# An LSTM's accumulator in two banks per half, and the projection's bias moved to VectorE

### Which function is being tuned?

```python
# layer 1 (mixer): factors a1, b1, a2, b2 come from cond through a small MLP
u   = einsum('btd,bdr->btr', x, a2)
mid = gelu(x @ base_down + einsum('btr,blr->btl', u, b2))
v   = einsum('blr,btl->btr', b1, mid)
x   = x + (x + mid @ base_up.T + einsum('bkr,btr->btk', a1, v))

# layer 2 (LSTM): H = 512, four gates
xz = x @ Wx + b                       # the projection and its bias
def step(h, c, xz_t):
    ai, af, ao, ag = split(xz_t + h @ Wh, 4)
    c = sigmoid(af) * c + sigmoid(ai) * tanh(ag)
    h = sigmoid(ao) * tanh(c)
out = x + hs
```

### What does the change do?

Each half's accumulator lies in two PSUM banks, two gates (128x128) in each. All matmuls of the recurrence are half as wide and twice as many. The last ones of a half are ordered so that the first bank is finished before the second, and VectorE transposes each bank on its own signal. VectorE takes the projection out of PSUM, scales it and adds the bias in one operation, every fourth step at the step's start; ScalarE's copy and GpSimd's addition are gone, and the bias is laid out for that during the setup. The mixer has two banks instead of three, so some of its waits move. The tile of h (`hs`) is laid out with time outermost.

```diff
-        banks = [ctx.enter_context(nc.psum_tensor(f"bank{i}", [P, 512], F32)) for i in range(8)]
+        bank_pairs = [ctx.enter_context(nc.psum_tensor(f"bank{i}", [P, 2, 512], F32)) for i in range(4)]
+        banks = [bank_pairs[i // 2][:, i % 2, :] for i in range(8)]
...
-        hs = take(P, KC, NB, 2 * TB)
+        hs = take(P, 2 * TB, KC, NB)
...
-        z_bank = banks[0:2]
-        proj_bank = banks[2:4]
-        mix_bank = banks[4:7]
+        z_pair = bank_pairs[0:2]
+        proj_bank = banks[4:6]
+        mix_bank = banks[6:8]
...
-        TURN_X_AT = (4, 9, 13, 17)
+        TURN_X_AT = (5, 9, 13, 17)
...
-                def add_bias(u, buf, q):
-
-                    pool.wait_ge(ev_ok, u + 1)
-                    pool.sem_inc(pace["pool"], 1)
-                    rows = xz_ev[buf].rearrange("p (h g r) -> p h g r", h=2, g=G)
-                    nc.gpsimd.tensor_tensor(rows, rows, bias_r[:].rearrange("p (g q h r) -> p q h g r", g=G, q=KC, h=2)[:, q],
-                                            ALU.add).then_inc(biased, 1)
...
-                def recur(parity, n_half, chunks, stop=False):
-
+                def recur(parity, n_half, chunks, which=(0, 1), stop=False):
 
                     for kb in chunks:
                         for part in range(2):
-                            for q in range(KC):
-                                mm = nc.tensor.matmul(
-                                    z_bank[n_half][32 * q:32 * q + 4 * NB, 0:256], h_st[:, parity, kb, :],
-                                    wh_v[part][:, kb, :, q, 64 * n_half:64 * n_half + 64],
-                                    start=False, stop=(stop and kb == chunks[-1] and part == 1), skip_group_check=True,
-                                    tile_position=(0, 32 * q))
+                            for i in which:
+                                for q in range(KC):
+                                    mm = nc.tensor.matmul(
+                                        z_pair[n_half][32 * q:32 * q + 4 * NB, i, 0:P], h_st[:, parity, kb, :],
+                                        wh_v[part][:, kb, 2 * i:2 * i + 2, q, 64 * n_half:64 * n_half + 64],
+                                        start=False, stop=(stop and kb == chunks[-1] and part == 1), skip_group_check=True,
+                                        tile_position=(0, 32 * q))
                     return mm
+
+                def finish(parity, n_half):
+
+                    for i in range(2):
+                        recur(parity, n_half, (2, 3), (i,), stop=True).then_inc(z_ps[n_half], 1)
...
                             pe.wait_ge(h_ok[1], t + 1)
-                            recur(s % 4, 0, (2, 3), stop=True).then_inc(z_ps[0], 1)
+                            finish(s % 4, 0)
                             recur(s % 4, 1, (1,))
-                            recur(s % 4, 1, (2, 3), stop=True).then_inc(z_ps[1], 1)
+                            finish(s % 4, 1)
...
-                def take_projection(u, buf, sent):
-
-                    act.wait_ge(proj_ps, u + 1)
-                    if sent is not None:
-                        act.wait_ge(ld_seed[buf], 16 * KC * sent)
-                    nc.scalar.activation(xz_ev[buf], proj_bank[buf][:], ACT.Identity, scale=proj_s).then_inc(ev_ok, 1)
...
+                def take_projection(u, buf, q, sent):
+
+                    dve.wait_ge(proj_ps, u + 1)
+                    if sent is not None:
+                        dve.wait_ge(ld_seed[buf], 16 * KC * sent)
+                    nc.vector.scalar_tensor_tensor(
+                        out=xz_ev[buf], in0=proj_bank[buf][:], scalar=w_scale[:, 0:1],
+                        in1=bias_r[:, D * q:D * (q + 1)], op0=ALU.mult, op1=ALU.add).then_inc(ev_ok, 1)
+
                 def to_lanes(half, t):
-                    dve.wait_ge(z_ps[half], t + 1)
-                    nc.vector.transpose(zt[half][:].rearrange("p a b -> p (a b)"),
-                                        z_bank[half][:, 0:256]).then_inc(zt_ok[half], 1)
+
+                    for i in range(2):
+                        dve.wait_ge(z_ps[half], 2 * t + (i + 1))
+                        nc.vector.transpose(zt[half][:, 4 * i:4 * i + 4, :].rearrange("p a b -> p (a b)"),
+                                            z_pair[half][:, i, 0:P]).then_inc(zt_ok[half], 1)
...
+                            if s % KC == 0:
+                                ahead = KC + s // KC
+                                take_projection(n * (2 * KC) + ahead, ahead & 1, ahead % KC, n * KC + ahead // 2)
```

More of the change, by code:

```diff
@@ L113, in lowrank_mixer_then_lstm @@
         xn = take(P, 2, NB, P)
+        bias_n = xn.rearrange("p a b c -> p (a b c)")
         kept = at[0]
@@ L224, in _ @@
                 sp.dma_start(w2_sb[0], w2_v[WT - 1]).then_inc(ld_w2[0], 16)
+                sp.wait_ge(br_ok, G)
                 for m in range(2):
@@ L251, in _ @@
                 pool.wait_ge(ws_step, 7)
[L252 to L255, removed]
+                rows = bias_r[:].rearrange("p (q h g r) -> p g (q h) r", q=KC, h=2, g=G)
+                for g in range(G):
+                    nc.gpsimd.tensor_scalar(rows[:, g], bias_n[:, g * D:(g + 1) * D].rearrange("p (a r) -> p a r", a=2 * KC),
+                                            z_units[:, 0:1], 0.5 if g < 3 else 1.0, ALU.mult, ALU.mult).then_inc(br_ok, 1)
                 pool.wait_ge(wlo_ok, 2 * KC)
@@ L389, in _ @@
                     act.dma_start(b1_sb, bias1.rearrange("(c p) -> p c", p=P)).then_inc(ld_bias, 16)
-                act.dma_start(bias_r[:], b.partition_broadcast(P)).then_inc(ld_br, 16)
+                act.dma_start(bias_n, b.partition_broadcast(P)).then_inc(ld_br, 16)
                 act.dma_start(bias_u, bias2.rearrange("(w p r) -> p w r", p=P, r=R)).then_inc(ld_bias2, 16)
@@ L527, in lowrank_mixer_then_lstm @@
         ld_seed = pair("ld_seed")
-        biased = sem("biased")
         ev_ok = sem("ev_ok")
@@ L549, in lowrank_mixer_then_lstm @@
         st_y = sem("st_y")
-        z_bank = banks[0:2]
-        proj_bank = banks[2:4]
-        mix_bank = banks[4:7]
+        z_pair = bank_pairs[0:2]
+        proj_bank = banks[4:6]
+        mix_bank = banks[6:8]
         wh_v = [w[:].rearrange("p k (g q c) -> p k g q c", g=G, q=KC) for w in (wh_hi, wh_lo)]
         out_v = out.rearrange("b (m t) (q j) -> m q t b j", t=TB, q=KC)
-        x2s_t = x2s.rearrange("p c (b t) -> p (c b) t", t=TB)
-        hs_t = hs.rearrange("p c b t -> p (c b) t")
         def mix_out(i):
-            return mix_bank[i % 3]
+            return mix_bank[i % 2]
         MIX_END, YT, HEAD = 32, 8, 220
@@ L579, in lowrank_mixer_then_lstm @@
         OUT_AT = [step_after(OUT0, 2 * TERMS * (B + 1)) for B in range(KC)]
+        X2_AT = [s + (s % KC == 0) for s in OUT_AT]
         with nc.Block() as block:
@@ L603, in _ @@
                 for u in range(KC):
-                    sp.wait_ge(biased, u + 1)
+                    sp.wait_ge(ev_ok, u + 1)
                     send_rows(u, u & 1, u, 0)
@@ L612, in _ @@
                             q, c = k % KC, k // KC
-                            sp.wait_ge(biased, n * (2 * KC) + (k + 5))
+                            sp.wait_ge(ev_ok, n * (2 * KC) + (k + 5))
                             sp.sem_inc(pace["sp"], 1)
@@ L642, in y_sum @@
                         y_t.rearrange("p (b c t) -> p b c t", b=2, c=KC),
-                        hs[:, :, 2 * i:2 * i + 2, bass.ds(((n + 1) & 1) * TB, TB)].rearrange("p c b t -> p b c t"),
+                        hs[:, bass.ds(((n + 1) & 1) * TB, TB), :, 2 * i:2 * i + 2].rearrange("p t c b -> p b c t"),
                         x2s[:, bass.ds(((n + 3) & (XS - 1)) * KC, KC), :].rearrange(
@@ L651, in y_scale @@
                     nc.gpsimd.tensor_scalar(y_t, y_t, 1.0 / H_SCALE, None, ALU.mult).then_inc(y_scaled, 1)
-                def add_bias(u, buf, q):
-                    pool.wait_ge(ev_ok, u + 1)
-                    pool.sem_inc(pace["pool"], 1)
-                    rows = xz_ev[buf].rearrange("p (h g r) -> p h g r", h=2, g=G)
-                    nc.gpsimd.tensor_tensor(rows, rows, bias_r[:].rearrange("p (g q h r) -> p q h g r", g=G, q=KC, h=2)[:, q],
-                                            ALU.add).then_inc(biased, 1)
-                for u in range(KC):
-                    add_bias(u, u & 1, u)
                 pool.wait_ge(state_ok, 5)
@@ L665, in _ @@
                     for s in range(TB):
-                        if s % KC == 0:
-                            add_bias(n * (2 * KC) + (KC + s // KC), s // KC & 1, s // KC % KC)
                         if s % YT == 2:
@@ L697, in mid_term @@
                     tokens = slice(P * half, P * half + P)
-                    if half == 0 and term == 0 and lc == 2:
+                    if half == 0 and term == 0 and lc == 1:
                         pe.wait_ge(um_ok, m + 1)
-                    if half == 0 and term == 0 and lc == 3:
-                        pe.wait_ge(mid_ok, m * KC + 1)
```

(55 more changed lines are left out.)

### Where does the old version spend its time?

How to read it: one execution, slowest core, us unless ns; L and a number is a source line. 1 busy time by engine, 2 the same in 40 slices (tenths; PEclk the granted TensorE clock), 3 DMA queues, 4 the chain that set the end, 5 groups by cost and what they waited for, 6 DMA issues and landing times.

```text
span 4137.0 us, 184273 instructions
## 1 busy us (share of the span) xinstructions
PE 3877.5 (94%) x74808; PEld 2746.3 (66%) x74808; DVE 2932.9 (71%) x14934; ACT 1888.7 (46%) x8598; POOL 562.0 (14%) x541
## 2 busy tenths in 40 slices
PE   4799999999999999999999999999999999999998
PEld 1476666666666666666666666666666666666665
DVE  3267777777777777777777777777777777777776
ACT  0044444444444444444444444444444444444444
POOL 0011111111111111111111111111111111111111
PEclk7999999999999999999999999999999999999999
DMA  9511111111111111111011111111111111111111
GB/s 291 188 25 31 28 28 26 28 31 30 29 29 31 26 27 29 31 28 31 24 30 29 31 30 27 31 26 28 31 28 30 30 29 26 27 31 31 28 31 26
DMA packets 141991, 162.51 MB, mean 39 GB/s; under 512 B 26296, under 2 KB 96952, under 8 KB 140000
## 3 DMA queue, kind: packets, MB, share of 16 engines
q1 hardware_dynamic: 137808, 145.37, 13.5%
q0 software_dynamic: 608, 4.26, 0.4%
q10 hardware_dynamic: 2736, 1.12, 0.1%
HBM read 65.13 MB, written 17.30 MB: 20 GB/s over the span
## 4 chain that ended last, share of the span: by engine, by line
PE 74%; DVE 13%; ACT 7%; issue 2%; POOL 0%; ACTq 0%; DMA 0%; SPq 0%; POOLq 0%; DVEq 0%
PE bank L773 43%; PE bank L762 18%; DVE z L940 5%; PE bank L734 5%; PE bank L703 5%; DVE zt L934 4%; ACT bank L840 3%; ACT gt L854 3%; DVE arena L968 1%; DVE parts L946 1%; DVE h_st L976 1%; PE bank L708 1%; PE bank L739 1%; ACT os L859 1%; DVE gt L953 1%
## 5 line engine op out<-in xcount | busy, mean ns | idle before, releaser
L773 PE MATMUL bank<-wh_hi,h_st 128*32 128x256 f16 x32768 | 1866.2, 274 | 157.3 <-DVE h_st L976 128.4
L773 PE MATMUL bank<-wh_lo,h_st 128*32 128x256 f16 x32768 | 1856.2, 273 | 4.1 <-issue 4.1
L854 ACT ACTIVATE gt<-z 128x64 f32<-128x64 f32 x2048 | 511.4, 250 | 2029.1 <-DVE z L940 2029.1
L934 DVE STREAM_TRANSPOSE zt<-bank 128x256 f32<-128x256 f32 x2048 | 917.9, 448 | 568.4 <-PE bank L773 562.0
L762 PE MATMUL bank<-wx_m,arena 128*128 128x512 f32 x2088 | 1169.8, 644 | 0.7 <-DVE arena L926 0.7
L773 PEld LDWEIGHTS bank<-wh_hi,h_st 128*32 128x32 f16 x32768 | 870.7, 96 | 445.6 <-DVE h_st L976 346.4
L840 ACT ACTIVATE bank<-arena,turn_mask 128x256 f32<-128x256 f32 x2050 | 942.9, 460 | 2.7 <-DVE arena L999 2.7
L773 PEld LDWEIGHTS bank<-wh_lo,h_st 128*32 128x32 f16 x32768 | 879.1, 97 | 13.2
L940 DVE TENSOR_TENSOR z<-zt 128x64 f32<-128x64 f32 x2048 | 583.3, 285 | 35.2
L658 POOL TENSOR_TENSOR arena<-arena,bias_r 128x512 f32<-128x512 f32 x260 | 330.9, 1273 | 1860.1 <-ACT arena L836 1860.1
L946 DVE SCALAR_TENSOR_TENSOR parts<-gt 128x32 f32<-128x32 f32 x2048 | 393.5, 192 | 243.6 <-ACT gt L854 243.6
(11 more groups left out here) (104 smaller groups left out, 1433.3 us busy)
## 6 DMA issues: line engine op xcount, KB each, us to landing
arena<-arena SPq DMA_DIRECT2D x1040, 64.0 KB, 2.0
arena<-in_L_cond_W_dram SPq DMA_DIRECT2D x16, 2048.0 KB, 17.8
arena<-in_x_dram SPq DMA_DIRECT2D x144, 128.0 KB, 3.2
out_dram<-arena SPq DMA_DIRECT2D x264, 64.0 KB, 1.7
arena<-in_L_cond_Wh_dram SPq DMA_DIRECT2D x4, 1024.0 KB, 23.1
arena<-in_L_cond_Wx_dram POOLq DMA_DIRECT2D x4, 1024.0 KB, 21.5
bias_r<-in_L_cond_b_dram ACTq DMA_DIRECT2D x1, 1024.0 KB, 5.3
arena<-in_L_cond_W_dram SPq DMA_DIRECT2D x1, 1024.0 KB, 8.8
```

The lines of the kernel that those rows point to most:

```text
L773: mm = nc.tensor.matmul(z_bank[n_half][32 * q:32 * q + 4 * NB, 0:256], h_st[:, parity, kb, :], wh_v[part][:, kb, :, q, 64 * n_half:64 * n_ ...
L854: nc.scalar.activation(gt[half][:, 0:8, :], z[half][:], ACT.Tanh, scale=gate_s).then_inc(gt_ok[half], 1)
L934: nc.vector.transpose(zt[half][:].rearrange("p a b -> p (a b)"), z_bank[half][:, 0:256]).then_inc(zt_ok[half], 1)
```

### How fast was the old version?

| | |
|---|---|
| time, median of 3 runs | 4142.78 us (4140.92 to 4146.46) |
| the profiled execution: time | 4141.09 us |
| the profiled execution: span | 4137.0 us |
| TensorE busy (matmuls) | 3877.5 us, 94% of the span |
| VectorE busy | 2932.9 us, 71% |
| ScalarE busy | 1888.7 us, 46% |
| GpSimd busy | 562.0 us, 14% |
| chain that ended last, by engine | TensorE 74%, VectorE 13%, ScalarE 7% |
| mean granted TensorE clock | 0.992 |

### Did it help?

Slower: a run takes 7.6% more time than it did.

| | before | after |
|---|---|---|
| time, median (lowest to highest of 4 runs) | 4142.77 us (4140.92 to 4146.46) | 4459.33 us (4442.18 to 4468.34) |
| ratio to before, 95% interval | | 1.0758 (1.072 to 1.0796) |
| the profiled execution: time / span | 4141.09 / 4137.0 us | 4442.18 / 4440.4 us |

What follows compares the result with a forecast made beforehand. Two nearly equal bounds on the 1024 recurrence steps: TensorE's work and the path from accumulator to h. Gains of 133 us and about 50 us, less 40 us, plus some for nearly bound steps: 4143 - 160 = 3980 us, range 3880 to 4120.

Steps and rivals of the forecast that it cites:

- The gain from GpSimd's bias work: Every fourth recurrence step: without GpSimd's bias addition, VectorE's sums lose their excess over 220 ns, saving about 133 us.
- VectorE's projection: VectorE's substitute for the bias work: an estimated 0.65 us, falling before the transposes where VectorE waits for TensorE anyway (568 us).
- The shorter path: Accumulator to h: last transpose 128x128, not 128x256, 0.2 us less per step, perhaps a quarter let through; about 50 us.
- TensorE's charge for narrower matmuls: Recurrence matmuls, twice as many at half width: a cost of 0.04 us per step, 40 us in all.
- the other 17 us of the forecast: Recurrence steps only nearly bound: "some gain" beyond the other terms, given no size of its own in the prediction.
- halves should take about 0.06 us; I charge 0.04 us per step: Recurrence matmuls on TensorE: four wide ones took 0.12 us, so four halves about 0.06 us; 40 us charged.
- The way to the other side: Recurrence matmuls not cheaper when narrower: 0.075 us for each four, 0.5 us more a step, about 4450 us; slower 0.21.

### Why was the prediction wrong?

The change was forecast to save 160 us, and it cost 317 us. The main cause of the measured time is the supply of TensorE's instructions, a term that the forecast did not have. Twice as many recurrence matmuls, each with a weight load, are 256 instructions a step besides the step's other work. The instruction queue brings 256 in one packet, so a step needs 1.08 packets (1103 in the 1024 steps), and when TensorE was short of them they came a median of 3.8 us apart. So a step takes about 4.1 us (the mean was 4.103 us) where its work is about 3.7 us. In the changed kernel 676 gaps of over 0.15 us between recurrence matmuls add up to 337 us, and TensorE goes on 1.41 us after a packet has landed.

Cutting the recurrence matmuls of the kernel before in two, and nothing else, took it from 4143.2 to 4508.05 us, with the same gaps. Giving the changed kernel one bank per half and wide matmuls again took it to 4016.1 us, and splitting the accumulator of one half alone, 0.83 packets a step, left it at 4064.95 us with 11 gaps.

By the terms of the forecast:

- The gain from GpSimd's bias work was forecast at 133 us from the excess of VectorE's sums. With the change but without the split accumulator the kernel took 4016.1 us, 127 us less than before, and the mean sum fell from 285 to 226 ns. The steps that had carried the bias work gave the gain: 129 us, by the traces. This term was right.
- VectorE's projection was put at 0.65 us, in time that VectorE waits anyway. It took 751 ns, and with it the kernel with one bank per half waited 17.5 us for h, against 128.4 us before. The place was right, the size a little low (VectorE's idle time before the transposes took it in: it fell from 568 to 372 us, and the projection took 195 us).
- The shorter path was put at 50 us. No run shows that gain. A transpose of 128x128 took 302 ns against 448 ns for 128x256, so the last one ends at most about 0.15 us sooner and not 0.2. Once the bias work was gone, TensorE waited only 17.5 us for h in the whole run, so there was little left to gain; with one half split it waited 27.4 us, and the median step took 3.68 us against 3.66 us. TensorE's own work sets those steps. This term was too large.
- TensorE's charge for narrower matmuls was put at 0.04 us a step. In the steps of the changed kernel without a gap the recurrence takes 1.90 us (median), against 1.86 us before. This term was right for the matmuls themselves. (The 0.12 us for four wide ones included the last ones' way through the array; their starts were 0.109 us apart.)
- The three terms add up to 143 us; the other 17 us of the forecast, for steps only nearly bound by the path, show in no run: with bias work gone, the three of four steps that had none got no shorter in the mean.
- The step that failed is "halves should take about 0.06 us; I charge 0.04 us per step": true of the array, but taken as TensorE's whole cost of twice the instructions. The supply of these instructions was put at nothing, and it cost some 0.4 us a step: the mean step was 4.103 us, against 3.686 us with wide matmuls. The page of before already showed an instruction queue with 597 packets, about one in two steps; with 512 more it is one in each step, and that was not set against anything.
- The way to the other side was said to be narrow matmuls that do not get cheaper with their width, 0.075 us for four, about 4450 us. The time is near that by luck, for the mechanism is not there: four took 0.055 us. The loss comes in gaps of about 0.4 us (median), not in the pace.

The Trainium skill, "Runtime: NRT & Kernel Launch", section "Instruction fetch mechanics", says that instructions are streamed in blocks of 16 KiB, 256 instructions, and that the cost of crossing into the next block is mostly hidden. The traces agree on the block (packets of 16,384 bytes, 64 bytes an instruction) and on hidden crossings in the kernel before: 592 packets in its loop and only 7 gaps in the recurrence's matmuls (4.1 us of idle time), one at each turn of the loop of 128 steps. In the changed kernel they are not hidden, and the measurement decides.

What stays open: why the packets come 3.8 us apart when TensorE is short of them. The trace shows the order (landing, 1.41 us until TensorE goes on, 1.2 us until the next transfer begins, 1.1 us of transfer), but no run changed one of these. Nor were instructions added that are not matmuls and weight loads, so the statement that the count of instructions matters, and not that of matmuls, rests on the size of the packets and the place of the gaps.

### What carries over to other kernels?

Count the instructions of an engine per stage, not only their busy time: cutting an operation in two can be nearly free for the array and still be paid in supply, and the instruction queue's packets on the page give the rate. Here the bound showed as idle time by "issue" at regular counts of instructions. A change of two parts is best timed in two: here one part gained 127 us, and the other lost 443 us against that.

### What did the runs show of the hardware?

- TensorE's instructions arrived in packets of 256, with a median of 3.8 us between two when TensorE was short of them (1109 packets) and 6.8 to 7.0 us when it was not (597). After a gap it went on 1.41 us after a packet's landing. 256 instructions of the narrow recurrence run in about 1.8 us (32 groups at 0.056 us), so a dense run of small matmuls outruns the supply.
- Narrow matmuls on four column groups cost the array nearly just what their width says: 0.0556 us for four of 128 columns, 0.109 us for four of 256.
- VectorE's addition of two tiles took 1.01 us instead of 0.22 us while GpSimd added the bias. Over the whole trace of before, the 255 sums that overlapped GpSimd's addition took 0.72 us in the mean, the others 0.22 us. With that work gone from GpSimd the mean sum fell from 285 to 226 ns, and the kernel without the split took 127 us less.
